# Edge-row products that share the four column groups between two tiles, in a graph network kernel

## The chip, the cores and the metric

The kernel runs on one core of one Trainium2 chip. The metric is the device time of one execution in microseconds (us), from the first to the last instruction and what lies around them; lower is better.

## The reference, cut to what matters

A graph of 3125 nodes with 16 features and 103,125 directed edges passes two normalised graph convolutions, a layer norm, and then two rounds of an edge-conditioned message pass with a GRU cell. The rounds are what matters here:

```python
w = relu(edgefeats @ fnet_w1 + fnet_b1) @ fnet_w2 + fnet_b2     # one 16 x 16 matrix per edge
W = w.reshape(-1, nc, nc)
for _ in range(NREPEATS):                                       # 2
    xj = hx[edge_src]
    m = jnp.einsum('ei,eio->eo', xj, W)
    agg = jax.ops.segment_sum(m, edge_dst, num_segments=n_nodes)
    agg = agg * inv_deg[:, None]
    hx = _gru_cell(agg, hx, gru_w_ih, gru_w_hh, gru_b_ih, gru_b_hh)
```

## The kernel before, in words

Edges are sorted by destination and cut into tiles of 128. A first stage (to about 307 us) computes the hidden rows of the edge network, which go to DRAM, and an adjacency, with which the two convolutions run. Then come the two message rounds, GRU1 and GRU2, from about 309 to 1200 us. Each goes over 812 tiles in 58 chunks of 14 (CH). The nodes that a tile's edges end at lie within 6 columns (WIN), its window; a chunk has 14 x 6 = 84 slots (SLOTS).

A matrix per edge is never made. For each tile the outer product of hidden row (32) and source features (16) is summed over the edges of each slot, and the second layer `w2` is applied to the sums. In one chunk c this goes through the engines as follows.

- **POOL** gathers the source features of 6 (even chunks) or 5 (odd chunks) of the 14 tiles with one indirect DMA each (L431), into one of four buffers; it waits for `summed` of chunk c-4.
- **TensorE, `pick`** (L1026): for the other 8 or 9 tiles, six bf16 products a tile of 208 or 192 columns select a source row out of the node table; the sums lie in pairs of tiles in five PSUM banks.
- **VectorE, `pick_low`**: a product for each pair of tiles (L731, 4 or 5 a chunk) and a reduction (L736) finish the choice.
- **VectorE, `widen`** (L757): source features times window give `xwin`, 14 x 6 x 16 columns. It waits for the gathers, for its own L736 and for ScalarE's copy of the window (L474).
- **TensorE, `window_sums`** (L1043, L1048): the edge-row products. For each tile, four products q with the hidden rows as weights (32 columns wide, column group q of the array, output partitions 32q to 32q+31) and a quarter of the features (6 x 4 = 24 columns) as moving operand. Then 7 small products (L1048) for the bias. An fp32 product shows as two records.
- **ScalarE, `copy_sums`** (L480) brings the sums to SBUF.
- **TensorE, `slot_sums`** (L1058, L1063): four products of 84 columns with `w2q`, one per column group, and two of 42 for the bias; ScalarE copies them (L486).
- **TensorE, `turn_slots`** (L1072): one product with `fold` adds the column groups and puts the 84 slots on partitions; ScalarE copies (L492).
- **VectorE, `make_place`** (L748) and **TensorE, `place_slots`** (L1079) move the slots to 64 columns of nodes; VectorE adds them to the accumulator (L697).

The order on each engine is written out by hand in its own `step`, and semaphores tie the engines together. TensorE's step c is place_slots(c-3), pick(c+1), turn_slots(c-2), window_sums(c), slot_sums(c-1). VectorE's is the hot keys of c+2 (L704), add_placed(c-3), widen(c), make_place(c-1), in GRU1 alone two tables for c+1 (L709, L715), then pick_low(c+1). Six steps are unrolled ahead of a loop of four steps a pass, and four behind it.

Of the kernel before, what the change touches and what calls it, by code (L numbers as in the profile page):

```python
# [17 lines left out]
CH = 14  # L18
CHUNKS = TILES // CH
# [11 lines left out]
WIN = 6  # L31
SLOTS = CH * WIN
SPAN = 64
BLK = 458
# [4 lines left out]
EW = ECH * HIDDEN  # L39
QW = WIN * 4  # L40
TW = CH * QW
XW = CH * WIN * FEAT
# [6 lines left out]
def gnn_kernel(nc, x_in, xg_in, src_in, src_flat, dst_in, first_in, edge_t, w1_in, b1_in, gw1_in, gb1_in, gw2_in, gb2_in,  # L49
               w2_in, b2_in, w2_four, b2_four, fold_in, wih_t, whh_in, bih_in, bhh_in, ident_in, iota_in, wide_in, twice_h, twice_l, slot_in, keys_in, out):  # L50
    f32, i32, bf16, f16 = mybir.dt.float32, mybir.dt.int32, mybir.dt.bfloat16, mybir.dt.float16
# [3 lines left out]
    with ctx:  # L55
        def sb(name, shape, dt=f32):
            return ctx.enter_context(nc.sbuf_tensor(name, shape, dt))
# [28 lines left out]
        sums_sb = [carve(TW + SLOTS) for s in range(2)]  # L86
        msg_sb = [carve(SLOTS) for s in range(2)]
        slots_sb = [carve(FEAT, SLOTS) for s in range(2)]
        place = [carve(SPAN, SLOTS) for s in range(2)]
        x1 = carve(NT * FEAT).rearrange("p (t f) -> p t f", f=FEAT)  # L90
# [14 lines left out]
        HOT_H, HOT_L = ECH * P // 2, ECH * LS * WIN // 2  # L105
        rings = sb("rings", [P, 5 * ALL + GROUP * FEAT + SLOTS])
        hot_h = [rings[:, s * HOT_H:(s + 1) * HOT_H].bitcast(bf16).rearrange("p (j h e) -> p j h e", h=P, e=2) for s in range(2)]
# [3 lines left out]
        gw1_blocks = rings[:, 5 * ALL:5 * ALL + GROUP * FEAT]  # L111
        slot_matrix = rings[0:CH + 1, 5 * ALL + GROUP * FEAT:5 * ALL + GROUP * FEAT + SLOTS]
        key_f, key_p = rings[:, 0:ALL], rings[:, ALL:2 * ALL]
# [9 lines left out]
        parts_all = rings[:, at:at + 3 * NT * FEAT // 2].bitcast(bf16)  # L123
        assert max(at + 3 * NT * FEAT // 2, 2 * (HOT_H + HOT_L)) <= 5 * ALL + GROUP * FEAT + SLOTS
        parts = parts_all.rearrange("p (k t f) -> p k t f", k=3, f=FEAT)
# [28 lines left out]
        slot_node = sb("slot_node", [SLOTS, CHUNKS])  # L154
        first_f = sb("first_f", [CH + 1, CHUNKS])
# [159 lines left out]
        def _(sp):  # L315
# [4 lines left out]
                     (slot_matrix, slot_in), (turned[:, :], xg_in), (gw1_blocks, gw1_in), (keys[:, :], keys_in),  # L320
                     (gw2_blocks[:, :], gw2_in), (b2_rows[:, :, :], b2_four), (w2q[:, :, :], w2_four), (fold[:, :], fold_in),
                     (wih[:, :], wih_t),
# [123 lines left out]
        def _(act):  # L446
# [35 lines left out]
            def copy_msg(g, c, s):  # L482
                act.wait_ge(slotted, c + (1 + g * CHUNKS))
                if later(c, 2):
                    act.wait_ge(slot_turned, c + (g * CHUNKS - 1))
                nc.scalar.activation(msg_sb[s], slot_bank[:, 0:SLOTS], ACT.Copy).then_inc(msg_copied, 1)  # L486

            def copy_slots(g, c, s):
                act.wait_ge(slot_turned, c + (1 + g * CHUNKS))
                if later(c, 2):  # L490
                    act.wait_ge(placed, c + (g * CHUNKS - 1))
                nc.scalar.activation(slots_sb[s], place_bank[0:SLOTS, 0:FEAT], ACT.Copy).then_inc(slots_copied, 1)  # L492

# [67 lines left out]
        def _(dve):  # L561
            chained = [0, 0, 0]

            def link(ins):
                chained[0] += 1
                ins.then_inc(v_step, 1)
                dve.wait_ge(v_step, chained[0])
# [85 lines left out]
            dve.wait_ge(xw_done, 1)  # L653
            nc.vector.tensor_copy(slot_node[:, :], xw_bank[0:SLOTS, NT * FEAT:NT * FEAT + CHUNKS])
            nc.vector.tensor_copy(y[:, :, :], xw_bank[:, 0:NT * FEAT].rearrange("p (t f) -> p t f", f=FEAT))
# [89 lines left out]
            def make_place(g, c, s):  # L745
                if later(c, 2):
                    dve.wait_ge(placed, c + (g * CHUNKS - 1))
                nc.vector.tensor_scalar(place[s], iota[0:SLOTS, 0:SPAN], slot_node[:, ds(c, 1)], None,  # L748
                                        ALU.is_equal).then_inc(place_ready, 1)
# [189 lines left out]
        def _(pe):  # L939
# [6 lines left out]
            pe.wait_ge(consts_in, 16 * (N_CONSTS + 1))  # L946
            mm(xw_bank[0:SLOTS, NT * FEAT:NT * FEAT + CHUNKS], slot_matrix, first_f[:, :], start=True, stop=True)

# [83 lines left out]
            def window_sums(g, c, s, r, n):  # L1032
                if later(c, 1):
                    pe.wait_ge(sums_copied, c + g * CHUNKS)
                pe.wait_ge(gathered[g][r], n * (16 * POOL_T[s]))
                pe.wait_ge(window_copied, c + (1 + g * CHUNKS))
                pe.wait_ge(xsrc_ready, c + (1 + g * CHUNKS))
                pe.wait_ge(xwin_ready, c + (1 + g * CHUNKS))
                pe.wait_ge(hidden_in[r], (n + g * SLOT_USES[r]) * 16)
                for j in range(CH):  # L1040
                    win = xwin[s][:, j * WIN * FEAT:(j + 1) * WIN * FEAT].rearrange("p (n i) -> p n i", i=FEAT)
                    for q in range(4):
                        mm(sum_bank[q * 32:(q + 1) * 32, j * QW:(j + 1) * QW],  # L1043
                           hidden_ring[r][:, j * HIDDEN:(j + 1) * HIDDEN], win[:, :, q * 4:(q + 1) * 4],
                           start=True, stop=True, tile_position=(0, 32 * q))
                for j in range(0, CH, 2):
                    q, at = j // 2 % 4, TW + j * WIN
                    last = mm(sum_bank[q * 32:(q + 1) * 32, at:at + 2 * WIN], xsrc_rows[r][:, j * FEAT:(j + 2) * FEAT],  # L1048
                              window[s][:, j * WIN:(j + 2) * WIN], start=True, stop=True, tile_position=(0, 32 * q))
                last.then_inc(summed, 1)  # L1050

            def slot_sums(g, c, s):
                pe.wait_ge(sums_copied, c + (1 + g * CHUNKS))
                if later(c, 1):
                    pe.wait_ge(msg_copied, c + g * CHUNKS)
                part = sums_sb[s][:, 0:TW].rearrange("p (m r) -> p r m", r=4)
                for r in range(4):
                    mm(slot_bank[r * 32:(r + 1) * 32, 0:SLOTS], w2q[:, r, :], part[:, r, :], start=True, stop=(r > 0),  # L1058
                       tile_position=(0, 32 * r), skip_group_check=True)
                to = slot_bank[0:32, 0:SLOTS].rearrange("p (j e n) -> p e j n", e=2, n=WIN)  # L1060
                plain = sums_sb[s][:, TW:TW + SLOTS].rearrange("p (j e n) -> p e j n", e=2, n=WIN)
                for e in range(2):
                    last = mm(to[:, e, :, :], b2_rows[:, e, :], plain[:, e, :, :], start=False, stop=True,  # L1063
                              tile_position=(0, 0), skip_group_check=True)
# [177 lines left out]
```

## Time and profile before

| | |
|---|---|
| median of 3 runs | 1228.55 us (1228.31 to 1229.84) |
| profiled execution: time | 1227.3 us |
| profiled execution: span from first to last instruction | 1225.5 us |
| TensorE busy (matmul) | 1063.2 us, 87% |
| VectorE busy | 1053.2 us, 86% |
| GpSimd (POOL) busy | 610.2 us, 50% |
| ScalarE busy | 577.8 us, 47% |
| mean granted TensorE clock | 0.95 |

Times in rows are from the span's start. In a row of a timeline stand the start, the length, the engine, the line, the operation, output and inputs, and the number of instructions merged into it; a bracket gives the idle time of that engine just before and what ended it. PE is TensorE's matmul, PEld its weight load, DVE VectorE, ACT ScalarE. Busy shares are averages over stages; POOL works in the two rounds alone.

### The profile page before, as it was taken

The page shows a single profiled execution, that of the slowest core. Times are in us where ns is not written, and L with a number is a line of the kernel's source. Part 1 is how long each engine was busy: PE and PEld are TensorE (multiplying, and loading weights), DVE is VectorE, ACT ScalarE, POOL GpSimd, SP SyncE. Part 2 cuts the span into 40 slices and gives each one's busy share as a digit, 9 for nine tenths or more (in the row PEclk, how much of TensorE's full clock was granted, in tenths as well). Part 3 has the DMA queues.
Part 4 walks back from the last instruction along what each step waited for, and adds up shares of the span by engine and source line. Part 5 has one row for each costly group of instructions (what it writes and reads, how often), then busy time and mean ns, then how long its engine had stood idle before and what let it go on. Part 6 is the DMA issues. An engine that isn't in the chain of part 4 may idle for free.

```text
span 1225.5 us, 63603 instructions
## 1 busy us (share of the span) xinstructions
PE 1063.2 (87%) x25186; PEld 954.6 (78%) x25187; DVE 1053.2 (86%) x1782; ACT 577.8 (47%) x1110; POOL 610.2 (50%) x642
## 2 busy tenths in 40 slices
PE   1888888766799999999999995899999999999984
PEld 1655655566688899999899885798999899989973
DVE  8899999753799999999999993888989999999973
ACT  0677767600444554455454442344455455445531
POOL 0000000000677777777777730777777777777720
PEclk9999899977799999999999995899999999999995
DMA  2222222210333332233233320333233223323300
GB/s 69 72 90 90 90 90 90 86 51 16 106 77 77 80 82 73 73 85 78 73 81 81 73 57 14 85 76 76 73 80 83 73 76 85 73 73 84 79 14 7
DMA packets 74222, 88.53 MB, mean 72 GB/s; under 512 B 17639, under 2 KB 58656, under 8 KB 74144
## 3 DMA queue, kind: packets, MB, share of 16 engines
q1 hardware_dynamic: 53728, 82.15, 21.9%
q0 software_dynamic: 20416, 5.27, 4.9%
q8 instruction: 58, 0.95, 0.3%
q14 instruction: 20, 0.16, 0.0%
HBM read 72.75 MB, written 14.60 MB: 71 GB/s over the span
## 4 chain that ended last, share of the span: by engine, by line
PE 65%; DVE 3%; issue 3%; ACT 0%; DVEq 0%; ACTq 0%
PE psum L1026 41%; PE psum L1043 13%; PE psum L1058 4%; PE psum L1048 2%; PE psum L1167 2%; PE psum L1079 1%; PE psum L1063 1%; PE psum L1072 1%; DVE arena L731 1%; DVE arena L736 1%; DVE arena L757 1%; PE psum L952 0%; DVEq L690 0%; DVE arena L916 0%; PE psum L959 0%
## 5 line engine op out<-in xcount | busy, mean ns | idle before, releaser
L431 POOL DMA_INDIRECT arena<-table_dram,gidx x638 | 610.0, 956 | 563.3 <-DMA table_dram<-rings 356.6
L1026 PE MATMUL psum<-rings,arena 128*128 128x208 bf16 (+1 forms) x5916 | 531.2, 250 | 8.8 <-DVE arena L704 5.1
L1026 PEld LDWEIGHTS psum<-rings,arena 128*128 128x128 bf16 x5916 | 504.5, 98 | 24.6 <-issue 16.4
L731 DVE TENSOR_TENSOR arena<-psum,arena 128x416 f32<-128x416 f32 x522 | 265.6, 560 | 30.0 <-PE psum L1026 23.4
L736 DVE TENSOR_REDUCE arena<-arena 128x128 f32<-128x1664 f32 x116 | 231.4, 1995 | 4.0
L757 DVE TENSOR_TENSOR arena<-arena,psum 128x1344 f32<-128x1344 f32 x116 | 180.2, 1554 | 23.7 <-ACT psum L474 17.2
L1043 PE MATMUL psum<-arena 128*32 128x24 f32 x12992 | 174.2, 193 | 16.2 <-DVE arena L757 4.9
L458 ACT ACTIVATE arena<-psum 128x416 f32 x272 | 146.8, 540 | 61.7 <-ACT arena L458 39.0
L1043 PEld LDWEIGHTS psum<-arena 128*32 128x32 f32 x12992 | 145.2, 109 | 36.9 <-issue 25.2
L480 ACT ACTIVATE arena<-psum 128x420 f32<-128x420 f32 x116 | 60.4, 520 | 232.8 <-PE psum L1048 232.8
L504 ACT ACTIVATE arena<-arena,ones 128x1024 bf16<-128x1024 f16 x116 | 139.4, 1202 | 18.4 <-PE psum L1026 5.7
L500 ACT ACTIVATE arena<-arena,keys 128x1024 f16<-128x1024 f16 x116 | 138.1, 1190 | 8.7 <-issue 8.6
L1001 PE MATMUL psum<-rings 128*128 128x156 bf16 x816 | 111.0, 249 | 4.9 <-DVE carry L676 4.9
L492 ACT ACTIVATE arena<-psum 84x16 f32<-84x16 f32 x116 | 20.8, 179 | 169.1 <-PE psum L1072 169.1
L1001 PEld LDWEIGHTS psum<-rings 128*128 128x128 bf16 x816 | 78.0, 100 | 16.7 <-DVE carry L676 5.0
L995 PE MATMUL psum<-carry,rings 128*128 128x26 bf16 x271 | 54.2, 200 | 35.7 <-ACT arena L458 24.5
L995 PEld LDWEIGHTS psum<-carry,rings 128*128 128x128 bf16 x271 | 27.0, 100 | 64.7 <-ACT arena L458 59.6
L669 DVE TENSOR_TENSOR rings<-iota_l,key_ln 128x1800 bf16<-128x1800 bf16 x68 | 74.1, 1090 | 0.0
L667 DVE TENSOR_TENSOR rings<-iota_h,src_h 128x1536 bf16<-128x1536 bf16 x68 | 65.1, 958 | 8.8 <-PE psum L995 7.2
L1058 PE MATMUL psum<-arena,w2q 128*32 128x84 f32 x928 | 62.0, 323 | 3.0 <-issue 2.1
L972 PE MATMUL psum<-w_blocks,edges_sb 79*128 79x192 f32 x272 | 64.1, 360 | 0.1
L704 DVE TENSOR_SCALAR arena<-arena,keys 128x1024 bf16<-128x1024 f16 x116 | 58.7, 507 | 0.1
(152 smaller groups left out, 841.8 us busy)
## 6 DMA issues: line engine op xcount, KB each, us to landing
arena<-hidden_dram SPq DMA_DIRECT2D x116, 224.0 KB
arena<-keys_dram SPq DMA_DIRECT2D x58, 288.0 KB
arena<-keys_dram SPq DMA_DIRECT2D x58, 256.0 KB
hidden_dram<-fresh SPq DMA_DIRECT2D x68, 192.0 KB, 1.9
arena<-table_dram,gidx POOLq DMA_INDIRECT x638
edges_sb<-in_edge_t SPq DMA_DIRECT2D x68, 78.0 KB
table_dram<-rings SPq DMA_DIRECT2D x4, 200.0 KB, 1.9
fresh<-in_dst SPq DMA_DIRECT2D x1, 408.0 KB
```

What stands on the lines that cost most here:

```text
L431: pool.indirect_dma_start(out=xsrc[c % 4][:, j, :], out_offset=None, in_=rows[ph], in_offset=bass.IndirectOffsetOnAxis(ap=gidx[:, t:t + 1] ...
L458: nc.scalar.activation(adj[:, :, ds(first[u], W)], adj_sum[u], ACT.Copy).then_inc(adj_kept, 1)
L500: nc.scalar.activation(key_far[s][:, 0:w], key_row[r][:, 0:w], ACT.Abs, bias=keys[:, 1:2], scale=-1.0).then_inc(key_far_made, 1)
L504: nc.scalar.activation(key_hot[s][:, EC:EC + w], key_far[s][:, 0:w], ACT.Relu, bias=ones[:, 0:1], scale=-1.0).then_inc(high_hot_ready, 1)
L731: nc.vector.tensor_tensor(picked[:, j:j + m, :, :], pick_bank[j // 2][:, 0:m * LOWS * FEAT].rearrange("p (j b f) -> p j f b", j=m, f=FEAT) ...
L736: nc.vector.tensor_reduce(xsrc[r][:, POOL_T[s]:CH, :], picked[:, 0:mine, :, :], AX.X, ALU.add).then_inc(xsrc_ready, 1)
L757: nc.vector.tensor_tensor(xwin[s].rearrange("p (j n i) -> p j n i", n=WIN, i=FEAT), xsrc[r].rearrange("p j (o i) -> p j o i", o=1).to_broa ...
L995: last = mm(adj_sum[u][:, :, 0:1], behind, carry[s][:, u, :], start=True, stop=False, skip_group_check=True)
L1001: last = mm(to, hot_h[s][:, tile // 2, :, tile % 2], hot_l[s][:, tile // 2, :, tile % 2].rearrange("p (l n) -> p l n", n=WIN), start=(firs ...
L1026: last = mm(pick_bank[j // 2][:, at:at + (t1 - t0) * FEAT], key_hot[s][:, a * EC + j * P:a * EC + (j + 1) * P], parts[:, k, t0:t1, :], sta ...
L1043: mm(sum_bank[q * 32:(q + 1) * 32, j * QW:(j + 1) * QW], hidden_ring[r][:, j * HIDDEN:(j + 1) * HIDDEN], win[:, :, q * 4:(q + 1) * 4], sta ...
L1058: mm(slot_bank[r * 32:(r + 1) * 32, 0:SLOTS], w2q[:, r, :], part[:, r, :], start=True, stop=(r > 0), tile_position=(0, 32 * r), skip_group ...
```

## The change

A tile's edge-row products become two of 48 columns (8 features by 6 slots) in place of four of 24. Even tiles use column groups 0 and 1, odd tiles 2 and 3, so two neighbouring tiles share the four groups, and a chunk has 28 products in place of 56. The sums have the same 336 columns as before. `slot_sums` now has eight products of 42 columns, two on each column group, in place of four of 84; the weights `w2_pair` put the results of the even tile in 16 of the 32 output rows and those of the odd tile in the other 16. What ScalarE copies of them is 42 columns in place of 84. `turn_slots` becomes two products, one for each half of the 128 partitions (column tiles of 64), with 64 weight columns each, in place of one with 84. Slots stand in two halves of 64 partitions with 42 used; the rest is set to zero once at the start of GRU1.

```diff
-QW = WIN * 4
-TW = CH * QW
+QW = WIN * FEAT // 2
+TW = CH // 2 * QW
...
                     win = xwin[s][:, j * WIN * FEAT:(j + 1) * WIN * FEAT].rearrange("p (n i) -> p n i", i=FEAT)
-                    for q in range(4):
-                        mm(sum_bank[q * 32:(q + 1) * 32, j * QW:(j + 1) * QW],
-                           hidden_ring[r][:, j * HIDDEN:(j + 1) * HIDDEN], win[:, :, q * 4:(q + 1) * 4],
+                    for half in range(2):
+                        q = j % 2 * 2 + half
+                        mm(sum_bank[q * 32:(q + 1) * 32, j // 2 * QW:(j // 2 + 1) * QW],
+                           hidden_ring[r][:, j * HIDDEN:(j + 1) * HIDDEN], win[:, :, half * 8:(half + 1) * 8],
                            start=True, stop=True, tile_position=(0, 32 * q))
...
-                part = sums_sb[s][:, 0:TW].rearrange("p (m r) -> p r m", r=4)
-                for r in range(4):
-                    mm(slot_bank[r * 32:(r + 1) * 32, 0:SLOTS], w2q[:, r, :], part[:, r, :], start=True, stop=(r > 0),
-                       tile_position=(0, 32 * r), skip_group_check=True)
+                part = sums_sb[s][:, 0:TW].rearrange("p (m r) -> p r m", r=FEAT // 2)
+                for r in range(FEAT // 2):
+                    q = r % 4
+                    mm(slot_bank[q * 32:(q + 1) * 32, 0:HALF], w2q[:, r, :], part[:, r, :], start=(r < 4), stop=(r > 4),
+                       tile_position=(0, 32 * q), skip_group_check=True)
...
-                nc.scalar.activation(msg_sb[s], slot_bank[:, 0:SLOTS], ACT.Copy).then_inc(msg_copied, 1)
+                nc.scalar.activation(msg_sb[s][:, 0:HALF], slot_bank[:, 0:HALF], ACT.Copy).then_inc(msg_copied, 1)
...
-                mm(place_bank[0:SLOTS, 0:FEAT], msg_sb[s], fold[:, :], start=True, stop=True).then_inc(slot_turned, 1)
+                for e in range(2):
+                    last = mm(place_bank[e * 64:(e + 1) * 64, 0:FEAT], msg_sb[s], fold[:, e * FEAT:(e + 1) * FEAT],
+                              start=True, stop=True, tile_position=(0, 64 * e))
+                last.then_inc(slot_turned, 1)
...
+                    if ph == GRU1:
+                        for s in range(2):
+                            nc.vector.memset(msg_sb[s][:, HALF:P // 2], 0.0)
```

What stands on TensorE in one step of a round, from the end of the picks to the placing product; the name before the arrow is the memory written, behind it what is read, then output partitions x columns and the count. Before:

```order
L1026 MATMUL psum<-rings,arena 128x192 x3
L1072 MATMUL psum<-fold,arena 84x16
L1043 MATMUL psum<-arena 32x24 x56
L1048 MATMUL psum<-arena 32x12 x7
L1058 MATMUL psum<-arena,w2q 32x84 x4
L1063 MATMUL psum<-arena,b_rows 32x7x6 x2
L1079 MATMUL psum<-arena 16x64
```

The same place on TensorE in the changed kernel, where the lines are a few numbers further down:

```order
L1030 MATMUL psum<-rings,arena 128x192 x3
L1078 MATMUL psum<-fold,arena 64x16 x2
L1048 MATMUL psum<-arena 32x48 x28
L1053 MATMUL psum<-arena 32x12 x7
L1064 MATMUL psum<-arena,w2q 32x42 x8
L1068 MATMUL psum<-arena,b_rows 32x42 x2
L1087 MATMUL psum<-arena 16x64
```

Nothing has moved past anything else: 71 fp32 products a step have become 48, and the picks are as they were.

On VectorE the one place that differs is the start of GRU1, between the zeroing of the accumulator and the gate biases. Before:

```order
L743 CAST rings<-rings 128x400
L808 MEMSET arena 16x3270
L810 MEMSET psum 128x84
L811 TENSOR_TENSOR arena<-arena,bhh 128x1200
L812 TENSOR_TENSOR arena<-arena,bih 128x25x32
```

And in the changed kernel:

```order
L744 CAST rings<-rings 128x400
L809 MEMSET arena 16x3270
L811 MEMSET psum 128x84
L814 MEMSET arena 128x22 x2
L815 TENSOR_TENSOR arena<-arena,bhh 128x1200
L816 TENSOR_TENSOR arena<-arena,bih 128x25x32
```

Two small memsets have been put in, once in the program.

## Rows read from the trace of the kernel before

**Rows 1.** Two stretches, GRU1 and GRU2: busy us, instructions, clock, DMA.

```profile
470.00:570.00 100.00, 96.98 (x2710) 90.46 (x2705) 96.11 (x162) 50.47 (x99) 74.12 (x77) 1.00 0.31 78
900.00:1000.00 100.00, 96.86 (x2701) 90.57 (x2699) 91.22 (x133) 50.38 (x98) 75.73 (x80) 1.00 0.31 78
```

**Rows 2.** Timeline of the first and last widen of each round, VectorE alone.

```profile
328.76 1.55 DVE L757 TENSOR_TENSOR arena<-arena,psum 128x1344 f32<-128x1344 f32 x1
...
734.54 1.55 DVE L757 TENSOR_TENSOR arena<-arena,psum 128x1344 f32<-128x1344 f32 x1
...
780.45 1.55 DVE L757 TENSOR_TENSOR arena<-arena,psum 128x1344 f32<-128x1344 f32 x1
...
1189.19 1.56 DVE L757 TENSOR_TENSOR arena<-arena,psum 128x1344 f32<-128x1344 f32 x1 [0.41 <-ACT psum L474]
```

**Rows 3.** Timeline of one step with nine picked tiles in GRU2, TensorE's matmuls.

```profile
923.97 4.81 PE L1026 MATMUL psum<-rings,arena 128*128 128x208 bf16 x54
928.61 0.26 PE L1072 MATMUL psum<-fold,arena 128*84 128x16 f32 x2
928.80 1.66 PE L1043 MATMUL psum<-arena 128*32 128x24 f32 x110
930.27 0.20 PE L1048 MATMUL psum<-arena 128*32 128x12 f32 x1
...
930.47 0.59 PE L1058 MATMUL psum<-arena,w2q 128*32 128x84 f32 x5
...
931.01 0.28 PE L1079 MATMUL psum<-arena 84*16 84x64 f32 x2
931.22 0.26 PE L1026 MATMUL psum<-rings,arena 128*128 128x208 bf16 x1
```

**Rows 4.** Timeline of slot and placing products a step earlier, TensorE's matmuls.

```profile
923.31 0.49 PE L1058 MATMUL psum<-arena,w2q 128*32 128x84 f32 x8
923.59 0.33 PE L1063 MATMUL psum<-arena,b_rows 128*32 128x42 f32 x4
923.76 0.28 PE L1079 MATMUL psum<-arena 84*16 84x64 f32 x2
```

**Rows 5.** Timeline of TensorE's weight loads in that earlier step.

```profile
922.73 0.19 PEld L1043 LDWEIGHTS psum<-arena 128*32 128x32 f32 x8 [0.19 <-issue]
...
923.21 0.14 PEld L1048 LDWEIGHTS psum<-arena 128*32 128x32 f32 x2 [0.18 <-issue]
```

**Rows 6.** Timeline of two steps in GRU1, VectorE alone.

```profile
541.96 0.48 DVE L704 TENSOR_SCALAR arena<-arena,keys 128x1024 bf16<-128x1024 f16 x1
...
542.48 1.54 DVE L757 TENSOR_TENSOR arena<-arena,psum 128x1344 f32<-128x1344 f32 x1
...
544.61 2.57 DVE L731 TENSOR_TENSOR arena<-psum,arena 128x416 f32<-128x416 f32 x5
...
549.24 0.51 DVE L704 TENSOR_SCALAR arena<-arena,keys 128x1152 bf16<-128x1152 f16 x1
...
550.22 1.55 DVE L757 TENSOR_TENSOR arena<-arena,psum 128x1344 f32<-128x1344 f32 x1 [0.35 <-ACT psum L474]
...
556.25 0.48 DVE L704 TENSOR_SCALAR arena<-arena,keys 128x1024 bf16<-128x1024 f16 x1
```

**Rows 7.** Timeline of one step in GRU2, VectorE alone.

```profile
924.79 1.56 DVE L757 TENSOR_TENSOR arena<-arena,psum 128x1344 f32<-128x1344 f32 x1
...
926.46 1.57 DVE L731 TENSOR_TENSOR arena<-psum,arena 128x416 f32<-128x416 f32 x3
928.43 0.89 DVE L731 TENSOR_TENSOR arena<-psum,arena 128x416 f32<-128x416 f32 x2 [0.40 <-PE psum L1026]
```

**Rows 8.** Gathers: one line's instructions, min/median/max ns, first and last start.

```profile
L431 POOL DMA_INDIRECT arena<-table_dram,gidx x638: 938/944/2101, 309.3 to 1172.8; - x160
```

**Rows 9.** Timeline of POOL: the first gather of chunk 1 in GRU2.

```profile
776.07 0.95 POOL L431 DMA_INDIRECT arena<-table_dram,gidx  x1 [0.30 <-issue]
```

**Rows 10.** DMA issues: operation, count, KB, median us to landing.

```profile
table_dram<-rings SPq DMA_DIRECT2D x4, 200.0 KB, 1.9
```

More of the change, by code:

```diff
@@ L32 @@
 SLOTS = CH * WIN
+HALF = SLOTS // 2
 SPAN = 64
@@ L49, in gnn_kernel @@
 def gnn_kernel(nc, x_in, xg_in, src_in, src_flat, dst_in, first_in, edge_t, w1_in, b1_in, gw1_in, gb1_in, gw2_in, gb2_in,
-               w2_in, b2_in, w2_four, b2_four, fold_in, wih_t, whh_in, bih_in, bhh_in, ident_in, iota_in, wide_in, twice_h, twice_l, slot_in, keys_in, out):
+               w2_in, b2_in, w2_pair, b2_pair, fold_in, wih_t, whh_in, bih_in, bhh_in, ident_in, iota_in, wide_in, twice_h, twice_l, slot_in, keys_in, out):
     f32, i32, bf16, f16 = mybir.dt.float32, mybir.dt.int32, mybir.dt.bfloat16, mybir.dt.float16
@@ L86, in gnn_kernel @@
         sums_sb = [carve(TW + SLOTS) for s in range(2)]
-        msg_sb = [carve(SLOTS) for s in range(2)]
-        slots_sb = [carve(FEAT, SLOTS) for s in range(2)]
-        place = [carve(SPAN, SLOTS) for s in range(2)]
+        msg_sb = [carve(P // 2) for s in range(2)]
+        slots_sb = [carve(FEAT) for s in range(2)]
+        place = [carve(SPAN) for s in range(2)]
         x1 = carve(NT * FEAT).rearrange("p (t f) -> p t f", f=FEAT)
@@ L747, in make_place @@
                     dve.wait_ge(placed, c + (g * CHUNKS - 1))
-                nc.vector.tensor_scalar(place[s], iota[0:SLOTS, 0:SPAN], slot_node[:, ds(c, 1)], None,
+                nc.vector.tensor_scalar(place[s], iota[:, 0:SPAN], slot_node[:, ds(c, 1)], None,
                                         ALU.is_equal).then_inc(place_ready, 1)
@@ L946, in _ @@
             pe.wait_ge(consts_in, 16 * (N_CONSTS + 1))
-            mm(xw_bank[0:SLOTS, NT * FEAT:NT * FEAT + CHUNKS], slot_matrix, first_f[:, :], start=True, stop=True)
+            mm(xw_bank[:, NT * FEAT:NT * FEAT + CHUNKS], slot_matrix, first_f[:, :], start=True, stop=True)
             def by_groups(to, weights, width):
@@ L1055, in slot_sums @@
                     pe.wait_ge(msg_copied, c + g * CHUNKS)
[L1056 to L1060 removed]
+                part = sums_sb[s][:, 0:TW].rearrange("p (m r) -> p r m", r=FEAT // 2)
[3 more added lines that the diff above has]
+                       tile_position=(0, 32 * q), skip_group_check=True)
                 plain = sums_sb[s][:, TW:TW + SLOTS].rearrange("p (j e n) -> p e j n", e=2, n=WIN)
                 for e in range(2):
[L1063 removed]
+                    last = mm(slot_bank[0:32, 0:HALF], b2_rows[:, e, :], plain[:, e, :, :], start=False, stop=(e == 1),
                               tile_position=(0, 0), skip_group_check=True)
@@ L1195 @@
     slot_matrix[0] -= 1
-    w2_four = np.zeros((4, HIDDEN, 4, HIDDEN), np.float32)
-    w2_four[:, :, :, 0:FEAT] = flat("L1_gnn_fnet_w2", (HIDDEN, 4, 4, FEAT)).transpose(1, 0, 2, 3)
-    b2_four = np.zeros((4, 2, FEAT, 2, 32), np.float32)
-    fold = np.zeros((4, 32, FEAT), np.float32)
-    for q in range(4):
-        for e in range(2):
-            b2_four[q, e, :, e, 0:FEAT] = flat("L1_gnn_fnet_b2", (FEAT, FEAT))
-        fold[q, 0:FEAT, :] = np.eye(FEAT)
+    by_tile = slot_matrix.reshape(CH + 1, CH // 2, 2, WIN).transpose(0, 2, 1, 3).reshape(CH + 1, 2, HALF)
+    slot_matrix = np.zeros((CH + 1, 2, P // 2))
+    slot_matrix[CH] = -1
+    slot_matrix[:, :, 0:HALF] = by_tile
+    slot_matrix = slot_matrix.reshape(CH + 1, P)
+    w2_pair = np.zeros((2, 2, HIDDEN, FEAT // 2, 2, FEAT), np.float32)
+    b2_pair = np.zeros((4, 2, FEAT, 2, 2, FEAT), np.float32)
+    for e in range(2):
+        w2_pair[e, :, :, :, e, :] = flat("L1_gnn_fnet_w2", (HIDDEN, 2, FEAT // 2, FEAT)).transpose(1, 0, 2, 3)
+        b2_pair[:, e, :, e, e, :] = flat("L1_gnn_fnet_b2", (FEAT, FEAT))
+    fold = np.tile(np.eye(2 * FEAT, dtype=np.float32), (4, 1))
     src = padded(np.asarray(inputs["src"]), ALL * P)
```

20 lines of the change are left out of this document (10 added, 10 removed).

## The prediction

> **What bounds the kernel now.** The change touches only the two message rounds, so I first took their length from the first and last widen of each [rows 2]: 57 steps in 734.54 - 328.76 = 405.8 us, 7.12 us a step, in GRU1, and in 408.7 us, 7.17 us, in GRU2. Then the busy times of a stretch of each round [rows 1]: TensorE's matmuls cover 97 of 100 us in both, VectorE 96 in GRU1 and 91 in GRU2, POOL 75. So TensorE ends most steps, but VectorE lies right behind it, and how near each of them is decides what a saving on TensorE is worth.
>
> Next, one TensorE step in order of time [rows 3]. A step with nine picked tiles takes 931.22 - 923.97 = 7.25 us: picks 4.64, turn 0.19, edge-row products 1.47 (928.80 to 930.27), the seven small window products 0.20, slot products 0.54, placing 0.21. Eight tiles pick for 48/54 of 4.64, 4.12 us. The mean of the two, 6.99, is 0.18 short of GRU2's step; that rest are waits which this step does not have, and I leave it as it is.
>
> What sets the price of the narrow products? 28 x 2 x 2 = 112 edge-row records of 24 columns take 1.47 us, 13 ns each, and the 14 small ones of 12 columns 0.20 us, 14 ns each [rows 3]. Twice the columns cost nothing more, so the price is per record. Part of it is standing still: twice in a step the weight loads are idle for 0.19 and 0.18 us with nothing to wait for [rows 5], in the middle of the small records. At 84 columns it is different: eight slot records take 923.59 - 923.31 = 0.28 us, 35 ns each [rows 4], and the columns set the pace.
>
> VectorE: two steps of GRU1 [rows 6] take 556.25 - 541.96 = 14.29 us. Not all is work. From the first L704 to widen it needs 0.52 us, in the second step 0.98, since ScalarE's window copy is late: 0.46 to win. The five L731 took 2.57 us, where in GRU2 three and two of them take 1.57 and 0.89 between waits [rows 7], 2.4 together less an overlap: 0.15 to win. That leaves 13.68, or 6.84 a step. In GRU2 L709 and L715 are missing: widen to L731 is 926.46 - 924.79 = 1.67 there [rows 7] and 544.61 - 542.48 = 2.13 here [rows 6], so its step needs 6.84 - 0.46 = 6.38.
>
> POOL looks half idle, but a gather is issued every 0.95 + 0.30 = 1.25 us [rows 9], 11 of them in two steps: 6.88 us a step. It may run almost four chunks ahead, so it is a matter of head start. Both rounds have 638/2 = 319 gathers [rows 8].
>
> **The change, part by part.**
>
> Edge-row products: 56 records fewer, each of the 56 left with 48 columns. Lower bound: one group alone moves 4 x 42 columns in 923.76 - 923.59 = 0.17 us, 1.0 ns a column [rows 4], and each group now gets 14 x 48 = 672 columns, so 0.67 us if the four overlap fully. Upper bound: the slot products move 8 x 84 columns in 0.28 us, which is 2.4 groups' worth; at that overlap 4 x 672 columns take 1.12 us. I take 0.80, nearer to the lower end: slot products read every fourth float, these read runs of eight, longer than today's runs of four, which pay for records and not columns. Saved 0.67 (0.35 to 0.80).
>
> Standing still: of the 140 records from the edge rows to placing, 92 are left, and they come more slowly, so I expect the pause in the slot products to go: 0.54 becomes the 0.28 + 0.17 = 0.45 of the undisturbed step [rows 4]. Saved 0.09 (0 to 0.09). The eight slot products of 42 columns are as many columns as four of 84, so 0.28 again. They read every eighth float; at twice the price a column it would be 0.28 more, a cost I keep for the rivals.
>
> Turn: two products with 64 weight columns in place of one with 84. Two more records, 0.03 us at 13 ns. There is a pause where the array changes from wide to narrow products: the turn's two records of 16 columns hold the next product off for 0.19 us, and placing's two of 64 columns hold the picks off for 0.21 [rows 3], against 0.17 for four bias records of 42 columns in a row [rows 4]. The half-wide turn makes one more such change, between pick and turn, and I price it at 0.13 (0 to 0.19). Cost 0.16.
>
> The Trainium skill, TensorEngine Tiling (Array Packing), section Key Properties, says that changing the tiling mode, not just the tile, drains TensorE. The trace agrees with its 0.19 and 0.21 us at the two changes. By that rule the turn has a cost of its own, TensorE's step is 0.13 longer than without it, and the end time is the same, since TensorE is not last by then.
>
> The rest: ScalarE's copies keep their count, and 42 columns for 84 only shorten one that nobody waits for. The memsets at the start of GRU1 are shorter than the 0.48 of an L704 with 1024 columns: 0.2 us together, once (0 to 1).
>
> TensorE's step: 0.67 + 0.09 - 0.16 = 0.60 us shorter (0.16 to 0.76): 6.52 in GRU1, 6.57 in GRU2. Over 114 steps that would be 68 us. It does not arrive whole:
>
> GRU1: VectorE needs 6.84 and is then last. Gain 0.28 x 57 = 16.0 us. Its two waits above must vanish for this; both are waits for work that TensorE then ends earlier (the picks, and the sums ahead of ScalarE's copy). POOL, from 309.3 on [rows 8], could issue its last gather at 309.3 + 318 x 1.25 = 706.8, which with 0.95 and a landing of 1.9 (of the nearest DMA with a time [rows 10]) is 709.6; the last widen then begins at 718.5. No limit here.
>
> GRU2: VectorE needs 6.38, TensorE 6.57, but POOL begins only when the table is stored. Chunk 1's first gather stands at 776.07 [rows 9], the round's last is 312 later: 776.07 + 390 = 1166.1, landed at 1168.9. The last widen stands at 1189.19 [rows 2], so at most 20.3 us can be won. That is 6.81 us a step, above what TensorE needs, so POOL's head start runs out and it ends the round. Gain 20.3 us.
>
> Sum against the profiled execution: 1227.3 - 16.0 - 20.3 + 0.2 = 1191.2 us. The median of the runs is 1.25 above that execution: **1192 us**. With VectorE's step between 6.80 and 6.95 and gathers that land up to 2 us later or earlier, 1186 to 1201.
>
> **The rivals.**
>
> Columns pay as in the slot products: edge rows 1.12, and the pause in the slot products stays. TensorE's step is 1.47 - 1.12 - 0.16 = 0.19 shorter and TensorE stays last: 114 x 0.19 = 22 us, 1207. For it: 84 columns do cost 35 ns. Against: 12 and 24 columns cost the same.
>
> POOL holds nothing back, say because gathers come faster when TensorE takes fewer records: GRU2 runs at TensorE's 6.57, 34 us, together 50: 1178. Against: 1.25 us stood between gathers with no wait for TensorE [rows 9].
>
> Same: each record has a price from below that eats the saving, 25 ns, so 56 x 25 = 1.40 us, and 1.40 + 0.16 - 0.09 is today's 1.47: 1228. Against: 13 ns is what a record costs now.
>
> The Trainium skill, TensorE: Matmul & The Clock Gate, section "Wait — 56ns, not 53.3ns?", has such a floor: start to start never below about 25 ns however few the columns. The trace has 13 ns a record where four column groups take turns, so the floor does not show in this form.
>
> Slower: the groups pay for all columns one after another, so that 48 columns cost twice 24. Then the edge rows stay at 1.47 and the turn's 0.16 less the pause's 0.09 is added: 0.07 x 114 = 8 us, 1236. It decides from 1.40 us for the edge rows on, or from dearer eighth floats, at 0.28 more a step together with the first rival. Against: 84 columns in 35 ns are already less than that.
>
> **How the numbers follow.** Forecast 0.58; columns as in slot products 0.17; values between these two, 1201 to 1206, 0.07; POOL no limit 0.05; same 0.07; slower 0.06. Faster by over 0.2% (2.5 us, about what a measurement of this kernel can tell from no change) 0.87, same 0.07, slower 0.06. The range from 1182 to 1210 leaves out the last three and little of the others.
>
> **What would show it.** TensorE: 6496 edge-row records in place of 12992, and from the turn's first to the edge rows' start 0.2 to 0.4 us; edge rows 0.67 to 1.12 long. VectorE busy about 99 of 100 us in GRU1 and without waits for L474 and L1026. POOL without waits for TensorE in GRU2, and widen late there because of gathers in its second half. TensorE idle ahead of the edge rows, waiting for widen. The prediction is wrong if TensorE still covers 97 of 100 us, if widen in GRU2 never waits for a gather, or if VectorE has waits of a new kind in GRU1.

## The result and the profile after

The changed kernel takes 1194.98 us in the median (1194.16 to 1196.88, 4 runs), the kernel before 1228.43 beside it: a ratio of 0.9752, with an interval from 0.9722 to 0.9783. The forecast was 1192 us. The profiled execution takes 1194.6 us with a span of 1192.8, against a forecast of 1191.2.

Timeline of the first and last widen of each round, VectorE of the changed kernel, as [rows 2]:

```profile
328.28 1.55 DVE L758 TENSOR_TENSOR arena<-arena,psum 128x1344 f32<-128x1344 f32 x1
...
720.22 1.55 DVE L758 TENSOR_TENSOR arena<-arena,psum 128x1344 f32<-128x1344 f32 x1
...
764.72 1.55 DVE L758 TENSOR_TENSOR arena<-arena,psum 128x1344 f32<-128x1344 f32 x1
...
1155.64 1.55 DVE L758 TENSOR_TENSOR arena<-arena,psum 128x1344 f32<-128x1344 f32 x1
```

GRU1 went from 405.8 to 391.9 us, 13.8 less, GRU2 from 408.7 to 390.9, 17.8 less. The stretch between the rounds gave 1.4 (45.9 to 44.5), the start 0.5, and behind the last widen 0.8 was lost (36.3 to 37.2). The sum is 32.7, the difference of the two spans. The start is scatter: in the runs of this document the first widen begins between 326.4 and 329.4 us, without an order by their edits.

Busy times in the stretches of [rows 1] (us, then TensorE's matmuls, its weight loads, VectorE, ScalarE and POOL with their instructions, clock, DMA):

```profile
470.00:570.00 100.00, 93.17 (x2139) 86.77 (x2136) 98.42 (x169) 52.73 (x101) 76.07 (x79) 1.00 0.34 80
900.00:1000.00 100.00, 92.49 (x2173) 86.23 (x2171) 92.06 (x141) 51.80 (x104) 75.62 (x81) 1.00 0.33 78
```

TensorE fell from 97 to 93 and 92. VectorE fills GRU1. In GRU2 no engine is full, so the waits must tell what ends its steps. First VectorE's in GRU1 (340 to 700 us), then in GRU2 (790 to 1165): who waits for what, us in total, times, longest:

```profile
DVE arena L758 <- DMA arena<-table_dram,gidx: 0.3, 1, 0.3
DVE arena L758 <- issue: 0.2, 1, 0.2
...
DVE arena L758 <- DMA arena<-table_dram,gidx: 25.3, 19, 1.9
```

In GRU1 it hardly waits, in GRU2 for the gathers. TensorE's waits over the whole span have changed as well; this is the largest total within the rounds:

```profile
PE psum L1048 <- DVE arena L758: 45.5, 71, 2.2
```

The edge rows now wait for VectorE's widen. So TensorE is no longer last. One of its steps with nine picked tiles and no wait, in GRU1, as [rows 3]:

```profile
571.11 4.81 PE L1030 MATMUL psum<-rings,arena 128*128 128x208 bf16 x54
575.84 0.29 PE L1078 MATMUL psum<-fold,arena 128*64 128x16 f32 x4
576.07 0.94 PE L1048 MATMUL psum<-arena 128*32 128x48 f32 x53
576.81 0.19 PE L1053 MATMUL psum<-arena 128*32 128x12 f32 x1
...
577.00 0.50 PE L1064 MATMUL psum<-arena,w2q 128*32 128x42 f32 x16
577.30 0.33 PE L1068 MATMUL psum<-arena,b_rows 128*32 128x42 f32 x4
577.47 0.28 PE L1087 MATMUL psum<-arena 128*16 128x64 f32 x2
577.67 4.29 PE L1030 MATMUL psum<-rings,arena 128*128 128x208 bf16 x48
```

It takes 6.56 us against 7.25. The edge rows start at 576.07 and end at 576.81, 0.74 with a pause in it; in half of all steps they take 0.65 or less, and never under 0.60. From the turn to the first edge row 0.23 us pass, against 0.19. In steps with a wait this time is longer, by 0.37 us in the mean of all steps in GRU1 and 0.46 in GRU2. Of its 6.86 us a step TensorE so needs 6.50 and 6.40 for itself, pauses included.

### The profile page after: what moved, and what is told of

Same layout as the page of the kernel before. It is cut to its first block, busy times and chain, and to the rows that moved or that the text cites. A ratio compares the mean times of both kernels' runs of the same rounds, so it can differ in the third digit from the quotient of the medians.

```text
span 1192.8 us, 52933 instructions
## 1 busy us (share of the span) xinstructions
PE 1001.9 (84%) x19850; PEld 894.8 (75%) x19851; DVE 1039.2 (87%) x1784; ACT 580.7 (49%) x1110; POOL 611.9 (51%) x642
## 4 chain that ended last, share of the span: by engine, by line
DVE 25%; PE 15%; issue 14%; POOL 9%; DVEq 4%; DMA 3%; ACT 0%; POOLq 0%
POOL arena L432 9%; PE psum L1030 8%; DVE arena L732 8%; DVE arena L737 7%; DVE arena L758 4%; DMA arena<-table_dram,gidx 3%; PE psum L1048 2%; PE psum L1175 2%; DVEq L732 1%; DVE arena L749 1%; DVEq L691 1%; PE psum L1064 1%; DVE arena L705 1%; DVE arena L710 1%; DVE arena L698 1%
## 5 line engine op out<-in xcount | busy, mean ns | idle before, releaser
L1030 PE MATMUL psum<-rings,arena 128*128 128x208 bf16 (+1 forms) x5916 | 531.1, 250 | 12.3 <-DVE arena L705 5.1
L1030 PEld LDWEIGHTS psum<-rings,arena 128*128 128x128 bf16 x5916 | 504.2, 98 | 27.8 <-issue 14.6
L732 DVE TENSOR_TENSOR arena<-psum,arena 128x416 f32<-128x416 f32 x522 | 258.2, 556 | 9.6 <-PE psum L1030 5.6
L1048 PE MATMUL psum<-arena 128*32 128x48 f32 x6496 | 100.9, 208 | 46.4 <-DVE arena L758 45.5
L1048 PEld LDWEIGHTS psum<-arena 128*32 128x32 f32 x6496 | 85.8, 109 | 54.5 <-issue 52.5
L493 ACT ACTIVATE arena<-psum 128x16 f32<-128x16 f32 x116 | 21.4, 184 | 193.6 <-PE psum L1078 193.6
L1064 PE MATMUL psum<-arena,w2q 128*32 128x42 f32 x1856 | 65.6, 255 | 0.2
```

Source lines behind the costliest of these rows:

```text
L732: nc.vector.tensor_tensor(picked[:, j:j + m, :, :], pick_bank[j // 2][:, 0:m * LOWS * FEAT].rearrange("p (j b f) -> p j f b", j=m, f=FEAT) ...
L1030: last = mm(pick_bank[j // 2][:, at:at + (t1 - t0) * FEAT], key_hot[s][:, a * EC + j * P:a * EC + (j + 1) * P], parts[:, k, t0:t1, :], sta ...
L1048: mm(sum_bank[q * 32:(q + 1) * 32, j // 2 * QW:(j // 2 + 1) * QW], hidden_ring[r][:, j * HIDDEN:(j + 1) * HIDDEN], win[:, :, half * 8:(hal ...
L1064: mm(slot_bank[q * 32:(q + 1) * 32, 0:HALF], w2q[:, r, :], part[:, r, :], start=(r < 4), stop=(r > 4), tile_position=(0, 32 * q), skip_gro ...
```

## The experiments

The theory after the result: TensorE is not last any more and has some 0.7 us a step to spare, by the sum of a step without pauses; VectorE ends GRU1, the gathers end GRU2. The main rival: TensorE still ends the steps. A second one: the gain is not that of the 56 edge-row products fewer, but of something else in the change.

**Edge rows twice.**

```diff
-                for j in range(CH):
+                for j in list(range(CH)) * 2:
```

> The 28 edge-row products of a chunk are issued twice, into the same sums; the result is the same. In the changed kernel they take 0.61 to 0.65 us a step, so TensorE's step grows by about 0.62. Theory (TensorE is no longer last: its undisturbed step sums to 5.88 with eight picked tiles and 6.40 with nine, mean 6.14, VectorE's in GRU1 to 6.81, POOL's to 6.88): TensorE's mean becomes 6.76, still under both, so 0 to 10 us more, 1195 to 1207. Rival (TensorE still ends the steps): 114 x 0.62 = 71 us more, about 1266.

Measured 1252.57 us, 1.0194 of before (1.0174 to 1.0214): 57.6 more than the changed kernel. The theory's 0 to 10 is missed, and the rival's 71 is nearer. The reason stands in the trace, a nine-tile step in GRU1:

```profile
552.39 0.29 PE L1078 MATMUL psum<-fold,arena 128*64 128x16 f32 x4
552.62 1.77 PE L1048 MATMUL psum<-arena 128*32 128x48 f32 x110
554.19 0.17 PE L1053 MATMUL psum<-arena 128*32 128x12 f32 x1
...
555.02 4.29 PE L1030 MATMUL psum<-rings,arena 128*128 128x208 bf16 x48
```

The edge rows last from 552.62 to 554.19, 1.57 us: the second half cost 0.8 to 0.9, not 0.62. Twice the best time would be 1.2; the rest is a pause. TensorE's own part of a step grew by about 0.94 in both rounds, 114 x 0.94 = 107 us, if TensorE had been last. The steps grew by 0.57 us in GRU1 and 0.45 in GRU2. So 0.4 to 0.5 a step was to spare, which are the 0.37 and 0.46 of waits above; the theory had counted 0.7, from a step without its pauses.

**Half of them twice**, to test that 0.4 to 0.5:

```diff
-                for j in range(CH):
+                for j in list(range(CH)) + list(range(CH // 2)):
```

> The changed kernel with the edge-row products of seven of the 14 tiles issued twice: 14 products, 28 records, more. By the run with all of them twice a record costs 13 to 15 ns in so long a row, so 0.36 to 0.43 us a step on TensorE. Theory (TensorE has 0.4 to 0.5 us to spare a step: with 28 products more, 0.97 us, the steps grew by only 0.57 and 0.45): 0 to 6 us more, 1195 to 1201. Rival (TensorE ends the steps): 114 x 0.4 = 45 us more, 1240.

Measured 1199.06 us, 0.9787 (0.9765 to 0.9809). Two busy rows of that run, as above:

```profile
470.00:570.00 100.00, 98.59 (x2529) 91.55 (x2517) 98.14 (x166) 53.31 (x103) 75.89 (x80) 1.00 0.33 79
900.00:1000.00 100.00, 98.56 (x2583) 91.61 (x2581) 94.53 (x138) 52.37 (x103) 75.87 (x80) 1.00 0.31 78
```

TensorE is filled to 98.6 of 100, it waits for no widen any more (340 to 700 and 790 to 1150 us), and the end moved by 4 us, not 45. The rival falls: what TensorE had to spare is just what was filled here.

**Edge rows in 56 products again**, in the new layout, all else as changed; the products of one tile and half stand in a row on one column group:

```diff
+                        to = sum_bank[q * 32:(q + 1) * 32, j // 2 * QW:(j // 2 + 1) * QW].rearrange("p (n i) -> p n i", i=FEAT // 2)
+                        for k in range(2):
+                            mm(to[:, :, k * 4:(k + 1) * 4], hidden_ring[r][:, j * HIDDEN:(j + 1) * HIDDEN],
+                               win[:, :, half * 8 + k * 4:half * 8 + (k + 1) * 4],
```

> Each edge-row product of 48 columns is issued as two of 24 again (56 a chunk), in the new layout; slot products, turn and copies stay as changed. Theory (the gain is that of 56 products fewer): edge rows take 1.2 to 1.5 us again, TensorE's step is back at 6.9 to 7.2 with the turn's 0.13 on top, and the time is that of the kernel before or a little more, 1222 to 1240. Rival (the gain came from the slot products, the smaller copies or the shorter code, the edge rows being paid by column): 1195 to 1200.

Measured 1252.99 us, 1.0193 (1.0172 to 1.0215). The gain is that of the 56 products fewer; the second rival falls. The same step as above in this run:

```profile
554.35 0.29 PE L1080 MATMUL psum<-fold,arena 128*64 128x16 f32 x4
554.58 1.70 PE L1050 MATMUL psum<-arena 128*32 128x24 f32 x109
556.10 0.20 PE L1055 MATMUL psum<-arena 128*32 128x12 f32 x1
...
556.97 4.21 PE L1030 MATMUL psum<-rings,arena 128*128 128x208 bf16 x47
```

From the turn to the next picks 2.62 us pass, with 56 products of 24 columns; with 56 of 48 columns, in the run with all of them twice, it was 555.02 - 552.39 = 2.63, and the two kernels take the same time within 0.5 us. Over a whole step twice the columns cost nothing; the number of records is what costs. But the run is also 24.6 us above the kernel before, over the 1240 that the theory allowed. In the profiled execution 4.7 us of that are one stop of TensorE in GRU1, on the first step behind its loop, waiting for nothing that the profile shows; the runs with all edge rows twice and with the groups in turn have one of 4.6 and 4.5 there, the kernel before and the changed kernel have nothing over 0.5 on this line. This is it in the run with the groups in turn:

```profile
726.94 0.29 PE L1089 MATMUL psum<-arena 128*16 128x64 f32 x1 [4.54 <-issue]
```

If every execution has it, the rest, (24.6 - 4.7) / 114, is 0.17 us a step that the other parts of the change cost TensorE; 0.13 of it is the turn, as its account below shows.

**The same, in turn over the four groups**, as the kernel before has them:

```diff
-                for j in range(CH):
+                for j in [j for m in range(0, CH, 2) for j in (m, m + 1, m + CH, m + CH + 1)]:
+                    k, j = j // CH, j % CH
```

> As the run with 56 edge-row products of 24 columns in the new layout (1252.99 us), but in the order of the kernel before: four products in a row on four different column groups, where that run put two in a row on one group. First reading of its 24.6 us over the kernel before (the slot products, the turn in halves and the added pause cost TensorE 0.2 us a step): the same time again, 1248 to 1256. Second reading (the order cost 0.07 us a step and the turn's 0.13 is all that the rest costs): 1228.4 + 114 x 0.13 = 1243, 1240 to 1246.

Measured 1251.27 us, 1.0173 (1.0147 to 1.0199), 21.5 over before. The rounds are as long as in the run before this one, within 0.9 us (424.2 and 415.4), so the order of the groups is not it. The second reading's 1243 is missed by 8 us, but 4.5 of them would be the stop, if every execution has it.

**Edge rows of half the columns**, half of the edge-row sums left out:

```diff
-                           hidden_ring[r][:, j * HIDDEN:(j + 1) * HIDDEN], win[:, :, half * 8:(half + 1) * 8],
+                           hidden_ring[r][:, j * HIDDEN:(j + 1) * HIDDEN], win[:, :, half * 8:half * 8 + 4],
```

> The 28 edge-row products have 24 columns in place of 48; half of the edge-row sums are left out. It prices a record against a column: if the columns set the price of the changed kernel's edge rows (0.91 ns a column of a group), they take 0.61 / 2 = 0.31 us; if the record does (11 ns each), they stay at about 0.6; if 13 ns a record of 24 columns as in the kernel before, 56 x 13 = 0.73. The time of the whole does not tell them apart: TensorE is not last by the theory, 1193 to 1196.

One run, 1192.17 us. Edge rows and small products of one step:

```profile
892.25 0.64 PE L1049 MATMUL psum<-arena 128*32 128x24 f32 x54 [0.35 <-DVE arena L758]
892.72 0.18 PE L1054 MATMUL psum<-arena 128*32 128x12 f32 x1
```

0.47 us for 56 records, 8.4 ns each, where 48 columns take 0.61 in an undisturbed step, 10.9 each. Neither price alone fits: half the columns save a quarter. And the two rounds are as long as in the changed kernel (392.2 and 390.8 us), with 0.14 less for TensorE's edge rows in such a step, as they must be if TensorE is not last.

**Six gathered tiles in every chunk.**

```diff
-POOL_T = (6, 5)
+POOL_T = (6, 6)
```

> Six tiles of every chunk are gathered by POOL in place of six and five by turns: half a gather a step more (1.25 us each), half a picked tile less on TensorE (0.25 us) and on VectorE (0.24 us). Theory (POOL's gathers end GRU2, and VectorE ends GRU1 with POOL close behind): 348 gathers a round in place of 319, 29 x 1.25 = 36 us more in GRU2 and about 29 in GRU1, 1255 to 1262. Rival (TensorE or VectorE ends both rounds): up to 114 x 0.25 = 28 us less, 1167 to 1185.

Measured 1256.69 us, 1.0223 (1.0201 to 1.0245), as the theory has it: less work on TensorE and VectorE made the kernel 62 us slower. Its steps of 7.43 and 7.45 us are close to six gathers of 1.25, 7.50. (The mean granted clock was 0.95 to 0.98 in these rounds and not 1.00: for short stretches TensorE, idle over 1 us in each step, was at 1.2 GHz in place of 2.4. That did not end the steps, since the idle time is a wait for widen.) VectorE's wait for gathers in its GRU1 (340 to 730 us) and in its GRU2 (830 to 1200):

```profile
DVE arena L758 <- DMA arena<-table_dram,gidx: 42.1, 42, 1.9
...
DVE arena L758 <- DMA arena<-table_dram,gidx: 63.7, 43, 2.7
```

**Fewer gathers in GRU2 alone.** `POOL_T` gets a row for each round and an entry for each of four chunks:

```diff
-POOL_T = (6, 5)
+POOL_T = ((6, 5, 6, 5), (6, 5, 5, 5))
```

> In GRU2 alone every fourth chunk has five gathered tiles in place of six (21 in four chunks, not 22); TensorE picks 0.25 tiles a step more (0.13 us), VectorE 0.12 us. Theory (gathers end GRU2): POOL's step becomes 5.25 x 1.25 = 6.56, TensorE's 6.14 + 0.13 and a pause of 0.27, 6.54, VectorE's 6.4 to 6.5; GRU2 runs at 6.60 to 6.75 in place of 6.86, GRU1 as before: 6 to 15 us less, 1180 to 1189. Rival (TensorE ends GRU2): 57 x 0.13 = 7 us more, about 1202.

Measured 1176.86 us, 0.9569 (0.9546 to 0.9593), 18 us below the changed kernel, a little more than the theory's most. GRU1 kept its 391.8 us, GRU2 fell to 374.2, 6.56 a step. Its busy row in GRU2:

```profile
900.00:1000.00 100.00, 98.59 (x2237) 92.35 (x2235) 97.97 (x149) 56.70 (x106) 75.92 (x80) 1.00 0.35 86
```

VectorE has no wait for a gather left there, and both TensorE and VectorE are full. More work on each of them made the round 17 us shorter: the gathers did end it.

**The slot-to-node matrix on ScalarE.**

```diff
-                nc.vector.tensor_scalar(place[s], iota[:, 0:SPAN], slot_node[:, ds(c, 1)], None,
-                                        ALU.is_equal).then_inc(place_ready, 1)
+                nc.scalar.activation(place_far[s], iota[:, 0:SPAN], ACT.Abs, bias=slot_node[:, ds(c, 1)], scale=-1.0).then_inc(place_far_made, 1)
+                act.wait_ge(place_far_made, c + (1 + g * CHUNKS))
+                nc.scalar.activation(place[s], place_far[s], ACT.Relu, bias=ones[:, 0:1], scale=-1.0).then_inc(place_ready, 1)
```

> The 128x64 slot-to-node matrix of every chunk is made by ScalarE (two instructions) in place of VectorE (0.16 us from start to start). Theory: VectorE's step in GRU1 falls from 6.81 to 6.65, and then POOL's 6.88 a step ends GRU1, its head start used up by the end of the round: 0 to 3 us less in GRU1 and nothing in GRU2, 1191 to 1196. Rival (VectorE alone ends GRU1, POOL is no limit there): 57 x 0.16 = 9 us less, 1186. Second rival (TensorE ends): no change, 1195.

Measured 1187.88 us, 0.9663 (0.9637 to 0.9688): 7 us less, which by the time alone would be the rival's 9. The steps tell otherwise: GRU1 takes 391.5 us as before the move. Its first half became 4.8 us shorter, its second 4.4 longer, and there stands, from 520 to 700 us, first this kernel, then the changed one:

```profile
DVE arena L764 <- DMA arena<-table_dram,gidx: 7.9, 7, 1.5
...
DVE arena L758 <- DMA arena<-table_dram,gidx: 0.3, 1, 0.3
```

So POOL does take over in GRU1 when its head start is used up, as the theory said. The 7 us came from where no theory looked, the run-out behind the rounds. A turn there, in the changed kernel and in this one:

```profile
726.92 0.40 PE L1078 MATMUL psum<-fold,arena 128*64 128x16 f32 x4 [2.44 <-DVE arena L698]
...
722.93 0.40 PE L1081 MATMUL psum<-fold,arena 128*64 128x16 f32 x4 [0.49 <-DVE arena L710]
```

The turn waits for VectorE's add_placed (L698), and that stood behind the last matrix on VectorE, which itself waited for TensorE, in the changed kernel:

```profile
724.52 0.26 DVE L749 TENSOR_SCALAR arena<-iota,slot_node 128x64 f32<-128x64 f32 x1 [2.58 <-PE psum L1087]
726.57 0.21 DVE L698 TENSOR_TENSOR arena<-arena,psum 16x64 f32 x1 [1.80 <-issue]
```

Without the matrix on VectorE this wait and the 1.80 behind it are gone from the run-out. Between the rounds 3.8 us fell away, 2.6 of them between the last widen and the last add_placed, and behind the last widen of GRU2 3.5. The start is 1.3 earlier, within its scatter, and GRU2 became 2.7 longer; what made it so, no run shows.

**Both, with fewer gathers in both rounds.**

```diff
+POOL_T = ((6, 5, 5, 5), (6, 5, 5, 5))
```

> Both together, with five gathered tiles in every fourth chunk of both rounds. Theory: GRU1 ends by VectorE at 6.81 - 0.16 + 0.12 = 6.77 in place of 6.88 (POOL 6.56, TensorE 6.54), 6 us less; GRU2 at 6.55 to 6.70, 9 to 17 us less; sum 1172 to 1181. Rival (TensorE ends both): 114 x 0.13 = 15 us more, 1210.

Measured 1167.16 us, 0.9501 (0.9467 to 0.9534): 5% below the kernel before, 28 us below the changed one, 5 us more than the theory's most. GRU1 takes 388.6 us, 3.3 less where the theory had 6, and GRU2 373.3, 17.6 less; the run-outs make up the rest.

**The turn in quarters**, on top of that:

```diff
-                for e in range(2):
-                    last = mm(place_bank[e * 64:(e + 1) * 64, 0:FEAT], msg_sb[s], fold[:, e * FEAT:(e + 1) * FEAT],
-                              start=True, stop=True, tile_position=(0, 64 * e))
+                for q in range(4):
+                    e, k = q // 2, q % 2
+                    last = mm(place_bank[q * 32:(q + 1) * 32, 0:FEAT], msg_sb[s][:, k * 32:(k + 1) * 32],
+                              fold[:, e * FEAT:(e + 1) * FEAT], start=True, stop=True, tile_position=(0, 32 * q))
```

> The version with five gathered tiles in every fourth chunk and the slot-to-node matrix on ScalarE (1167.16 us, TensorE busy 98 of 100 us in GRU2), with the turn as four products of 32 weight columns on the four column groups, the width of the edge rows, in place of two of 64. From the last pick to the first edge row 0.40 us pass there. Theory (0.13 of that is the extra change of array width that the turn in halves made): 0.27 plus 0.04 for four records more, 0.31, and where TensorE ends the steps, in GRU2, 57 x 0.09 = 5 us less, 1160 to 1164. Rival (a turn pays by its products, whatever their width): 0.45 to 0.50, and 1170 to 1173.

Measured 1167.48 us, 0.954 (0.9516 to 0.9563): no change. From the last pick to the turn 0.18 us pass as in the changed kernel, but from the turn to the first edge row 0.08 in place of 0.23, in nearly every step that has no wait there:

```profile
924.73 0.26 PE L1083 MATMUL psum<-fold,arena 128*32 128x16 f32 x8
924.82 0.94 PE L1052 MATMUL psum<-arena 128*32 128x48 f32 x55
```

That is 0.26 in all for four records more, better than the theory's 0.31. Yet GRU2 did not become shorter, 377.3 us. VectorE's wait for gathers is back there, which it did not have in the run before:

```profile
DVE arena L765 <- DMA arena<-table_dram,gidx: 11.6, 14, 2.0
```

The 5 us were promised to an engine that shared the end with POOL: 5.25 gathers of 1.25 us are 6.56 a step, and GRU2 stood at 6.55. Why the round even grew by 4 us is not shown.

**The turn in quarters where TensorE is last**, on the run in turn over the groups:

> The run with 56 edge-row products of 24 columns in turn over the groups (1251.27 us, 21.5 over the kernel before, TensorE last in both rounds), with the turn as four products of 32 weight columns. Theory (the extra change of array width costs 0.14 us a step and is most of that): 114 x 0.14 = 16 us less, 1233 to 1238. Rival (the width of the turn costs nothing that the end shows; the eight slot products do): 1248 to 1254.

Measured 1245.51 us, 1.0149 (1.0128 to 1.0169): 5.8 less, 0.05 a step. Both ranges are missed. In the profiled executions 8.5 us lie between the two kernels, and 4.5 of them are the stop of TensorE behind its loop, which this run does not have. The turn's 0.14 is there, 0.08 from turn to edge rows in nearly every step of both rounds, but the products behind it became longer: in GRU1 (340 to 700 us) the edge rows of nine-tile steps from 1.45 to 1.46 in the mean, from the first small product to the slot products from 0.29 to 0.34, and in eight-tile steps 1.38 to 1.43 and 0.47 to 0.53. GRU2 kept its length, 415.4 to 414.2. So what the turn saves is there and most of it is taken back by pauses.

## Why the prediction was right, and where its terms missed

**What bounds the rounds** held: TensorE before, VectorE in GRU1 and POOL's gathers in GRU2 after, and the end came at 33.5 us of the 36.4 forecast. The runs with the matrix on ScalarE (GRU1's first half 4.8 us shorter), with six gathered tiles, with fewer in GRU2 and with 14 products more show all three.

**The edge rows** were mis-sized: forecast 0.80 (0.67 to 1.12), measured 0.66 in the mean, 0.65 or less in half of all steps and 0.60 at best. The lower bound took 1.0 ns a column from bias records on one group; the edge rows paid 0.91 at best. The upper end was far off: 0.61 us over 56 records of 48 columns are 0.23 ns a column, where the slot products' 35 ns over 84 columns are 0.42. Whether the runs of eight floats make that difference, as the prediction supposed, no run tests. The slot products themselves, now reading every eighth float, take 0.30 (577.00 to 577.30 above) for the 0.28 forecast, so the dearer floats that were kept for the rivals did not come. The Trainium skill, TensorE: Matmul & The Clock Gate, section "Wait — 56ns, not 53.3ns?", has a floor of about 25 ns from start to start; records in turn over four column groups stood at 8.4 to 10.9 here, and the measurement decides.

**The starting point** was read off one step with a pause: its 1.47 us of edge rows, 13 ns a record, are 1.38 in the mean of the kernel before and 0.94 in its fastest steps, 8.4 ns a record. So the edge rows gave 0.71 and not 0.67. The 0.18 us a step that the prediction left aside as waits are pauses as well: in the rounds of the kernel before, TensorE waits for no other engine from 340 to 700 and from 790 to 1180 us.

**The pause** in the slot products did not go, as the term of 0.09 had it: from the first of them to placing it is 0.56 us in the mean before and 0.61 after. It fell where none was forecast to, from the first small product to the slot products, 0.39 to 0.22. These two faults went opposite ways, which is luck. TensorE's step, forecast 0.60 shorter at 6.52 and 6.57, came out at 6.50 in GRU1 and 6.40 in GRU2, 0.64 and 0.77 shorter. (The prediction's bounds for this sum, 0.16 to 0.76, do not follow from its terms, which give 0.13 to 0.86.) The end time does not hang on it, as TensorE is not last.

**The turn** was forecast at 0.16 more. The trace has 0.13: 0.18 and 0.23 around it where it was 0.08 and 0.18. The turn in quarters shows that it is the change of width: when turn and edge rows have the same one, 0.14 of it is gone with more records. The Trainium skill, TensorEngine Tiling (Array Packing), section Key Properties, has TensorE drain at a change of tiling mode; the trace agrees, with 0.23 against 0.08 us.

**GRU1** was to gain 16.0 and gained 13.8. VectorE's steps are as forecast, here three widens in a row, as [rows 6]:

```profile
540.27 1.53 DVE L758 TENSOR_TENSOR arena<-arena,psum 128x1344 f32<-128x1344 f32 x1
...
546.81 1.53 DVE L758 TENSOR_TENSOR arena<-arena,psum 128x1344 f32<-128x1344 f32 x1
...
553.91 1.54 DVE L758 TENSOR_TENSOR arena<-arena,psum 128x1344 f32<-128x1344 f32 x1
```

From widen to widen they take 6.54 and 7.10, mean 6.82 for the 6.84 forecast. What is missing is one stop at the first widen behind VectorE's loop, which the forecast had not looked at; the profile shows nothing that it waits for:

```profile
700.25 1.56 DVE L758 TENSOR_TENSOR arena<-arena,psum 128x1344 f32<-128x1344 f32 x1 [2.25 <-issue]
```

The kernel before has 1.1 us of such a stop at the end of this round.

**GRU2** was to gain 20.3 and gained 17.8. The gathers were on time: the last was issued at 1150.03, and chunk 1's first at 758.81, 391 before it, where 390 were forecast. But the last widen stood 5.6 us behind the last gather and not 2.8. The last three widens wait for no gather; TensorE had stood still on the first step behind its loop, and VectorE waited 2.0 us in all for the picks, most of it here:

```profile
1134.70 5.68 PE L1030 MATMUL psum<-rings,arena 128*128 128x192 bf16 x45 [3.51 <-issue]
...
1138.88 0.59 DVE L732 TENSOR_TENSOR arena<-psum,arena 128x416 f32<-128x416 f32 x1 [1.01 <-PE psum L1030]
```

So neither round missed by the pace of the engine that ends it; each lost some 2 us behind the end of a loop. And the head start ran out earlier than in the second half, where the list of signs had put it: widen waits for gathers 12.4 us up to 975 us and 13.0 behind it. One of the 19 waits:

```profile
886.00 1.56 DVE L758 TENSOR_TENSOR arena<-arena,psum 128x1344 f32<-128x1344 f32 x1 [1.68 <-DMA arena<-table_dram,gidx]
```

**The other signs** stood, but for one: 6496 records, VectorE at 98 of 100 us in GRU1 without a wait for the window copy (L475) or the picks (L1030) up to 700 us, TensorE idle ahead of the edge rows. POOL was to have no wait for TensorE in GRU2; it still waited for `summed` (L1053), in 14 places, 4.3 us in all, and none of them over 0.3: that is no more than the time between two gathers.

**The rivals.** Columns as in slot products, a price of 25 ns a record and columns one after another are shown wrong by the edge rows' 0.61 us and by the equal times of 56 products with 24 and with 48 columns; POOL no limit by GRU2's waits for gathers and the run with fewer of them.

## What to carry to other kernels

When the engine that ends each step is relieved, the gain goes only as far as the second, and which engine that is differs by stage: work it out for each stage from sums of that stage's rows, and count the pause into the step. A feeder that looks a quarter idle (POOL at 76 of 100 us) can still end a stage, if its issue period times its count is longer than the others' step; shifting a quarter of a tile a step away from it was worth 18 us here, more than half of what the change itself brought. And before a further saving, ask which engine stands within 1% of the one that is saved on.

## What the runs showed of the hardware

Small fp32 products pay by the record more than by the column, and the pauses between them grow with their number. From the last pick to the next picks, medians of the nine-tile steps of GRU1 in each trace: 2.01 us for 96 records, 1.98 for 96 with edge rows of half the columns, 2.47 for 124, 2.64 for the 142 of the kernel before, 2.84 and 2.85 for 152, whether of 24 or of 48 columns, and 2.84 for 156. From 96 to 124 and to 152 that is 15 to 16 ns for each record more, although a record within an undisturbed row takes 8.4 ns (24 columns) or 10.9 (48). The last run fits it roughly: its step has 14 records more than the kernel before, 0.21 to 0.23 us by this price, and it took (1245.5 - 1228.1) / 114 = 0.15 more a step. What TensorE stands still for in these pauses the profile does not show, and it stays open. The same holds for the stops of 1 to 5 us on the first step behind a loop: they come and go between kernels that differ in a few instructions (in GRU1 TensorE has one of 4.5 to 4.7 us in three of the runs, VectorE one of 1.1 in the kernel before and of 2.25 in the changed one), so a difference of that size between two times need not come from the steps.
